# Adding gathered rows on TensorE two chunks at a time

**Profiler page.** How to read it: one execution, slowest core, us unless ns; L and a number is a source line. 1 busy time by engine, 2 the same in 40 slices (tenths; PEclk the granted TensorE clock), 3 DMA queues, 4 the chain that set the end, 5 groups by cost and what they waited for, 6 DMA issues and landing times.

```text
span 2318.8 us, 30914 instructions
## 1 busy us (share of the span) xinstructions
PE 1662.6 (72%) x11641; PEld 1073.3 (46%) x11641; DVE 1336.5 (58%) x2302; ACT 983.5 (42%) x2363; POOL 1098.1 (47%) x1069
## 2 busy tenths in 40 slices
PE   5687776666777766766777756567777768888866
PEld 3344434444445434444445424344455436666645
DVE  6676744666667445766666545676676454343336
ACT  3465663224544442334453551345354533343334
POOL 0000016475456436565546355564655377666630
PEclk8899988888888878878888978788888879999877
DMA  4010023132223333232223232232222343322311
GB/s 135 10 24 15 19 43 103 55 103 88 73 81 96 76 64 92 73 98 78 87 76 94 62 91 74 81 102 71 89 85 87 70 150 99 92 85 89 91 46 37
DMA packets 93417, 178.67 MB, mean 77 GB/s; under 512 B 21452, under 2 KB 50264, under 8 KB 93016
## 3 DMA queue, kind: packets, MB, share of 16 engines
q0 software_dynamic: 50688, 138.48, 21.0%
q1 hardware_dynamic: 42584, 38.23, 5.9%
HBM read 151.46 MB, written 9.44 MB: 69 GB/s over the span
## 4 chain that ended last, share of the span: by engine, by line
PE 38%; DVE 22%; another core or an unknown queue 17%; ACT 11%; issue 8%; DMA 1%; SPq 1%; POOL 1%; DVEq 0%; POOLq 0%; ACTq 0%
PE c L1613 5%; DVE pool_c L1238 4%; PE pb L1513 2%; PE pa L1513 2%; PE ta L1543 2%; DVE ssq L1132 2%; PE tb L1394 2%; DVE pool_a L1155 2%; ACT pool_a L771 2%; ACT pool_a L836 2%; DVE pool_a L1185 2%; PE sc L1588 1%; PE pa L1561 1%; PE ta L1394 1%
## 5 line engine op out<-in xcount | busy, mean ns | idle before, releaser
L729 POOL DMA_INDIRECT pool_c<-rows_of_x,idx x1056 | 1095.3, 1037 | 1130.1 <-DVE idx L1328 414.7
L1613 PE MATMUL c<-ident,pool_c 128*128 128x128 f32 x2112 | 334.6, 301 | 76.9 <-DVE pool_c L1238 64.2
L1613 PEld LDWEIGHTS c<-ident,pool_c 128*128 128x128 f32 x2112 | 275.0, 156 | 159.7 <-issue 81.3
L1238 DVE TENSOR_TENSOR pool_c<-pool_c 128x768 f32<-128x768 f32 x352 | 331.4, 952 | 18.9 <-DMA pool_c<-rows_of_x,idx 18.7
L860 ACT ACTIVATE prob<-sc,nmax 128x128 f32<-128x128 f32 x512 | 178.8, 373 | 0.1
L771 ACT COPY pool_a<-tb 128x512 f32<-128x512 f32 x188 | 112.6, 599 | 72.1 <-remote 37.2
L1543 PE MATMUL ta<-vmix,pool_a 128*64 128x64 f32 x1024 | 80.0, 238 | 84.1 <-ACT pool_a L771 77.5
L1513 PE MATMUL pb<-wqkv,pool_a 128*128 128x512 f32 x192 | 122.0, 722 | 18.7 <-DVE xm L1160 8.7
L1155 DVE TENSOR_TENSOR pool_a<-ta,rinv 128x512 f32<-128x512 f32 x64 | 44.3, 692 | 155.9 <-remote 108.3
L1142 DVE TENSOR_REDUCE nmax<-sc 128x8 f32<-128x1024 f32 x64 | 77.0, 1203 | 90.7 <-remote 85.2
L1513 PE MATMUL pa<-wqkv,pool_a 128*128 128x512 f32 x192 | 116.9, 695 | 16.7 <-DVE pool_a L1185 9.8
(11 more groups left out here) (413 smaller groups left out, 3353.5 us busy)
## 6 DMA issues: line engine op xcount, KB each, us to landing
pool_c<-rows_of_x,idx POOLq DMA_INDIRECT x1056
vmix<-vring SPq DMA_DIRECT2D x128, 128.0 KB
rows_of_x<-x2tok SPq DMA_DIRECT2D x16, 256.0 KB
xtok<-in_x SPq DMA_DIRECT2D x4, 512.0 KB
x_of_all<-x2tok SPq DMA_DIRECT2D x8, 256.0 KB
out<-pool_c SPq DMA_DIRECT2D x8, 256.0 KB, 2.3
wqkv<-in_wqkv SPq DMA_DIRECT2D x1, 1536.0 KB
xtok<-x_of_all SPq DMA_DIRECT2D x3, 512.0 KB
```

The lines of the kernel that those rows point to most:

```text
L729: pool.indirect_dma_start(gat[:, n % GB, s, :], None, tables[b % 2], bass.IndirectOffsetOnAxis(ap=idx[:, t, SC * c + s:SC * c + s + 1], ax ...
L1238: V.tensor_tensor(g4, g4, wv, ALU.mult).then_inc(SEM["c_prod"], 1)
L1613: ins = mm(out[:, c:c + P], x, ident[:], start=(i == 0 and k == 0), stop=(i == BCH - 1 and k == len(parts) - 1), is_transpose=True, skip_g ...
```

**Starting point.**

| | before |
|---|---|
| median of three runs | 2320.98 us |
| the profiled execution: its own time, its span | 2320.98 us, 2318.8 us |
| granted TensorE clock, mean | 0.851 |
| busy: TensorE matmul, weight load | 1662.6 us (72%), 1073.3 us (46%) |
| busy: VectorE, ScalarE, GpSimd | 1336.5 us (58%), 983.5 us (42%), 1098.1 us (47%) |
| chain that ended last | TensorE 38%, VectorE 22%, unknown 17%, ScalarE 11%, issue 8% |

**Reference program.**

```python
pos = jnp.clip(base + s_idx * freq_avg + phase_avg, 0.0, Ll - 1.0)   # 33 positions per token
lo = jnp.floor(pos).astype(jnp.int32)
hi = jnp.minimum(lo + 1, Ll - 1)
g_lo, g_hi = xh[b_ix, lo], xh[b_ix, hi]
g = g_lo + frac[..., None, None] * (g_hi - g_lo)
out_h = jnp.einsum('blshd,blhs->blhd', g, w)
return _silu(out_h.reshape(Bb, Ll, Cc) @ out_w.T)
```

**Change tried.** The step that adds chunk n on TensorE exists only for odd n now, and adds chunks n - 1 and n, at the place in TensorE's list where n was added before. Each of the two still waits for its own product and still signals its own sum, so the semaphores count as before. The lists of the other engines don't change.

```diff
@@ second_steps
         if n >= LAG:
-            steps.append(("acc", n - LAG))
+            if (n - LAG) % 2:
+                steps.append(("acc", n - LAG))
@@ SECOND_KEYS
-    "acc": lambda n: [(("sum", n // BCH), ("c0",))] if n % BCH == 0 else [],
+    "acc": lambda n: [(("sum", n // BCH), ("c0",))] if n % BCH == 1 else [],
@@ TensorE
+            def add_chunk(b, n):
+
+                j, i = divmod(n, BCH)
+                if i == 0:
+                    wait_free(pe, ("sum", j), b)
+                out = psum[where[(b, "sum", j)][0]]
+                wait(pe, "c_prod", b, n + 1)
+                c = P * (i // NCH)
+                parts = [gat[:, n % GB, s, D * h:D * (h + 1)] for s in range(SC) for h in range(2)]
+                for k, x in enumerate(parts):
+                    ins = mm(out[:, c:c + P], x, ident[:], start=(i == 0 and k == 0),
+                             stop=(i == BCH - 1 and k == len(parts) - 1), is_transpose=True, skip_group_check=True)
+                ins.then_inc(SEM["c_acc"] if i < BCH - 1 else full(("sum", j), b), 1)
+
@@ second
                 elif what == "acc":
-                    (the body that add_chunk now holds, for n = a[0])
+                    for n in (a[0] - 1, a[0]):
+                        add_chunk(b, n)
```

**Estimate beforehand.** No single engine was taken to bound the kernel: TensorE (72% busy) and VectorE (58%) wait for each other in fixed order. 2321 - 12 (stalls) + 4 (doubled groups) = 2313 us, 2288 to 2340 us for 8 in 10.

**After the run.** The edit cost 2.8% of the run time.

| | before | after |
|---|---|---|
| median of twelve runs each | 2320.97 us | 2387.96 us |
| ratio, 95% interval | | 1.0283 (1.0249 to 1.0318) |
| the profiled execution's span | 2318.8 us | 2385.7 us |
| granted TensorE clock, mean | 0.851 | 0.834 |
| first to last start of the score maximum on VectorE (64 tiles, four batches) | 1707.8 us | 1757.3 us |

The kernel became 67 us slower. The medians hold all twelve runs; the ratio leaves out two of the changed kernel's, which were over 1.5% above its fastest. The last two lines split the profiled spans at a point that both kernels pass: 49.5 us are lost while chunks stand among attention steps, and 16.1 us in the last part, where the last batch's chunks stand among the experts. The two differences add up to 65.6 of the spans' 66.9 us.

What follows compares the result with a forecast made beforehand.

Steps and rivals of the forecast that it cites:

- TensorE's stalls for products go, and 12 us of that reach the end: TensorE's sums of gathered rows: half of about 64 us matmul stalls, 32 us, should go; some 12 us reach the end.
- the share of the chain that TensorE holds on average: Chain that ended last: TensorE holds 38% of it, used to turn 32 us of saved stalls into some 12 us.
- Doubled groups cost 4 us net: TensorE's list: a doubled group delays the next attention product by 0.82 us, the empty slot often returns it; 4 us net.
- The rival that doubled groups bring most of the loss: Follow-up theory: doubled groups on TensorE obstruct attention products, 45 to 70 us even without gathers; no chance given.
- A refill one chunk later costs nothing as long as VectorE does not wait for rows: GpSimd's refill of even buffers: one chunk later, priced at nothing since VectorE waits for gathers only 18.7 us.
- That wait will not reach VectorE at all: GpSimd's 358.8 us wait for buffers should not reach VectorE: six buffers run ahead, three 1.04 us gathers fit a pitch.
- The slower side, five chunks ahead becoming four: VectorE's products wait for rows, doubled groups sit on the attention chain: about 2338 us; slower by over 0.5% had 0.26.

**Why the prediction was wrong.**

The forecast was 2313 us, a little faster; the change made the kernel 67 us slower, 2387.96 against 2320.97 us (ratio 1.0283). The main cause is that GpSimd's gathers are held back. An even chunk's buffer comes free only with its odd neighbour, so that gathers go out later and in runs of at least six, where 48 of 117 runs had been of three (up to the last score maximum, pauses under 0.9 us counted as none). While gathers are under way, VectorE and ScalarE are released late from waits for TensorE's results; with the gathers held back more of these waits fall on the chain of the attention. Two measurements show it. With TensorE's groups left as they were and only the refill of the even buffers held back until the odd neighbour was added, the kernel took 2365.59 us against 2329.89 us beside it, 36 us of the loss by itself. With the gathers of the first three batches left out of both kernels after their first six chunks, they took 2001.64 and 2022.68 us, and the stretch from first to last score maximum, which the change had made 49.5 us longer, differed by 7.8 us.

The waits go with the time. VectorE's waits for which the profile names no releaser come, up to the last score maximum, to 255.2 us before and 300.8 us after, and to 290.9 us with the refill alone held back; the stretch from first to last score grew by 49.5 us with the change and by 37.7 us with the refill alone. With the gathers left out these waits are 1.8 us in the kernel before and gone in the changed one.

- *TensorE's stalls for products go, and 12 us of that reach the end.* The stalls went: before the matmuls of the sum TensorE waited 64.2 us for products and 25.8 us after the change, 38 us less where 32 were expected. Their worth at the end didn't show: even without gathers in the first three batches the pairs made that stretch 7.8 us longer. That the end gains by the share of the chain that TensorE holds on average is borne out by no run.
- *Doubled groups cost 4 us net.* No run has this term alone. Without the gathers, stalls saved and groups doubled came together to 7.8 us of loss, where the forecast had 8 us of gain. The rival that doubled groups bring most of the loss fell with that number.
- *A refill one chunk later costs nothing as long as VectorE does not wait for rows.* This step failed. Up to the last score maximum the condition held: VectorE waited for rows 0.7 us in all with the change and not at all with the refill alone held back, and that refill cost 36 us. The way it took was not the rows but the waits for TensorE: before the reader of the weighted attention sum, idle time with an unnamed releaser rose from 108.3 to 196.4 us. With the refill alone held back it was 164.6 us, and with the gathers left out such waits were gone from that line. The chunks' pitch, put at about 4 us, is 5.3 us on average (352 chunks added between 358.5 and 2234.1 us), which left the rows more room than the forecast thought and didn't help.
- *That wait will not reach VectorE at all.* It did in the last batch, where VectorE had waited for rows before the change too: its waits for rows rose from 18.7 to 52.6 us in the whole kernel, nearly all of it there. The part behind the last score maximum became 16.1 us longer, and 19.1 us longer in the two kernels without the earlier gathers, where the last batch was still gathered. No run took this apart: the rows come later there, groups are doubled, and the change also moved expert steps up to three chunks forward in every engine's list. With the refill alone held back in the first three batches that part was 10.8 us longer in its profile, with the last batch's steps as before, so a part of the 16.1 us need not come from the last batch.
- *The slower side, five chunks ahead becoming four, was seen, and put at 2338 us.* It named the right event, the later refill, but priced it by VectorE's wait for rows and the doubled groups, and came to 17 us where 67 us were measured.

Two other explanations were tried. That the copies of values into vmix land late behind the gathers: with these copies and their wait left out, the two kernels took 2304.15 and 2383.79 us and stood 80 us apart, so it is not that. That gathers in close succession are at fault was not settled: with the odd chunk's refill on the changed kernel held back for another chunk's product, the time rose to 2418.56 us, but the odd chunk's gathers then ran into the next even chunk's, and most runs were still of six. That gathers which come later cost more, in runs about as long, fits this; how much of the change's loss is due to longer runs stays open.

A third explanation stays beside the cause. The granted clock fell from 0.851 to 0.834, and TensorE's matmuls outside the sum were busy some 30 us longer (1662.6 less 334.6 us before, 1672.3 less 314.8 us after). No run parts the clock from the refill, so some of the loss may have come through it; with the gathers left out the clocks were 0.898 and 0.897.

Left open is how a gather delays TensorE's results. The trace shows on which side. Of the signals up to the last score maximum that can be told to be TensorE's, 279 of 1172 came more than 1 us after the record of the work had ended in the kernel before, 256 of 1166 after the change, 301 of 1203 with the refill alone held back, and 3 of 1261 in the kernel before with the gathers left out, while none of VectorE's 1139 and of ScalarE's 336 in the kernel before did. So it is TensorE's work or its signals that are late, not the readers. After the change late signals are no more frequent than before, so what grew is what stood waiting for them. Leaving the gathers out took GpSimd's work on them, the traffic and the wait for rows away together. Why a later gather meets more of the chain than an earlier one is read from the waits, and wasn't tried step by step.

TensorE's records end up to 12 us before a waiting reader starts. The Trainium skill, Perfetto Trace Analysis, section "Summary: the profiler window per engine type", says that TensorE's window ends at an estimate and leaves out the signal's way to the others. The trace agrees that these records don't date the release: the weighted sum recorded before 1252 us was read at 1263.38 us by a VectorE that stood idle.

**What to carry to other kernels.**

A buffer that is released later can delay more than the reader of its data: the transfer that it gates moves to another place in time, and what runs there may pay for it, here with 36 us though VectorE didn't wait for the rows held back. Before pricing a batched release by the consumer's waits, look at which waits of other engines end just behind the transfers' runs, above all those for which the trace names no releaser. A quick test is to hold back the release alone and leave the rest of the kernel as it was. And where lists are merged by the number of their steps, taking steps out moves all the others: compare the order of every engine before and after.

**What the runs showed of the hardware that was not expected.**

The gathers of this kernel cost far more than any wait for their rows shows. Leaving those of the first three batches out, but for six chunks, took 320 us off the kernel (2321.94 to 2001.64 us), where VectorE had waited for none of their rows: its 18.7 us of such waits lie in the last batch. And the idle time with an unnamed releaser before the score maximum, 85.2 us over 24 times, was gone. The granted clock was 0.898 instead of 0.851 and TensorE's matmuls were busy 1573.9 us instead of 1662.6, so a part of the 320 us may be the clock's.

The score maximum in the kernel before without these gathers, and what it waited for:

```profile
L1157 DVE TENSOR_REDUCE nmax<-sc x64: 1160/1173/1240, 101.8 to 1482.7; 128x8 f32<-128x1024 f32 x64
...
  PE sc L1603: 5.0, 12
```

The Trainium skill, SBUF — State Buffer, section "SBUF: two separate sides", holds that a transfer can't be slowed by a computing engine's operation, nor the other way round, because the two use separate ports. No run here tests this: leaving the gathers out took GpSimd's own work on them, 1095.3 us busy with all of them, away together with the transfers, so the 320 us can't be put down to either.
